# Three edits in a decoder layer: order of a DMA queue, hand-over of two PSUM banks, and a deeper pipeline for keys and values

**Profile.** One profiled execution on the slowest core, in us unless ns is written; L12 is line 12 of the kernel. 1 busy time (PEld: TensorE's weight loads), 2 busy tenths in 40 slices (PEclk: granted clock), 3 DMA queues, 4 the chain that ended last, 5 costly groups with the idle time before them and its releaser, 6 DMA issues. The chain is left out here.

```text
span 3010.2 us, 64131 instructions
## 1 busy us (share of the span) xinstructions
PE 2552.8 (85%) x21550; PEld 1721.4 (57%) x21550; DVE 2217.8 (74%) x4534; ACT 1904.7 (63%) x4303; POOL 564.1 (19%) x937
## 2 busy tenths in 40 slices
PE   4888999999999998997774399988898989889877
PEld 3677777777777777776342244444444444444444
DVE  4555667665666676664557799999998989899856
ACT  3555555554555555552443289989898989899822
POOL 1434333233434343250222000000000000000000
PEclk9999999999999999999997699999999999999989
DMA  2001010010001010000232189999999999999810
GB/s 47 8 22 22 22 23 22 19 22 7 21 22 23 22 23 22 22 12 19 74 78 59 30 166 199 198 188 205 192 197 186 198 188 198 190 192 199 183 49 13
DMA packets 931973, 269.51 MB, mean 90 GB/s; under 512 B 885300, under 2 KB 924984, under 8 KB 930872
## 3 DMA queue, kind: packets, MB, share of 16 engines
q1 hardware_dynamic: 931640, 265.20, 44.3%
HBM read 43.72 MB, written 15.08 MB: 20 GB/s over the span
## 5 line engine op out<-in xcount | busy, mean ns | idle before, releaser
L1971 DVE TENSOR_REDUCE gmax<-a_ps 128x1 f32<-128x512 f32 (+1 forms) x1664 | 1001.6, 660 | 67.0 <-PE a_ps L1868 63.0
L1946 ACT ACTIVATE prob<-e_ps,bias,a_sq 128x1024 int16<-128x1024 f32 (+1 forms) x896 | 982.3, 1098 | 75.9 <-PE e_ps L1878 75.2
L1868 PE MATMUL a_ps<-K,Q 128*128 128x512 bf16 (+1 forms) x1664 | 570.1, 380 | 14.8 <-DMA a_sq<-sq_all 13.5
L1878 PE MATMUL e_ps<-K,Q 128*128 128x512 bf16 (+1 forms) x1664 | 506.1, 380 | 77.6 <-ACT prob L1946 46.7
L920 DVE SCALAR_TENSOR_TENSOR conv<-raw,cw,conv 128x1024 f32<-128x1024 f32 x192 | 274.8, 1432 | 81.0 <-ACT conv L746 79.0
L1878 PEld LDWEIGHTS e_ps<-K,Q 128*128 128x128 bf16 x1664 | 136.5, 98 | 280.6 <-ACT prob L1946 198.6
L1894 PEld LDWEIGHTS o_ps<-V,pT 128*128 128x128 f16 (+1 forms) x6528 | 226.7, 96 | 122.7 <-issue 29.1
L1894 PE MATMUL o_ps<-V,pT 128*128 128x16 bf16 (+1 forms) x6528 | 232.8, 170 | 35.5 <-DMA pT<-prob 34.6
L441 PE MATMUL pj<-xnT,wk 128*128 128x512 f32 x512 | 240.4, 609 | 21.2 <-DMA wk<-in_L_attn_W_qkvz 11.1
L1868 PEld LDWEIGHTS a_ps<-K,Q 128*128 128x128 bf16 x1664 | 153.4, 98 | 168.0 <-DVE gmax L1971 46.5
L745 ACT COPY raw<-pj 128x512 f32<-128x512 f32 x128 | 74.7, 584 | 259.9 <-PE pj L441 259.9
(11 more groups left out here) (250 smaller groups left out, 4565.2 us busy)
## 6 DMA issues: line engine op xcount, KB each, us to landing
wk<-in_L_attn_W_qkvz SPq DMA_DIRECT2D x16, 768.0 KB, 4.7
K<-k_parts SPq DMA_DIRECT2D x16, 600.4 KB, 6.9
k_parts<-k3T SPq DMA_DIRECT2D x25, 384.0 KB, 4.2
cx<-in_ctx SPq DMA_DIRECT2D x25, 256.0 KB, 3.8
pT<-prob SPq DMA_TRANSPOSE x384, 3.9
wo<-in_L_attn_W_out SPq DMA_DIRECT2D x16, 256.0 KB, 4.9
lane_n_dram<-NT SPq DMA_DIRECT2D x256, 8.0 KB, 1.9
V<-Vq SPq DMA_DIRECT2D x16, 204.0 KB, 7.2
```

The costliest lines, as they stand in the source:

```text
L1868: nc.tensor.matmul(a_ps[(i % UNITS + k) % ARING][:, 0:ga(k).stop - ga(k).start], Q[hp][:, t * P:(t + 1) * P], K[hp][:, ga(k)], start=True, ...
L1878: last = nc.tensor.matmul(e_ps[(i + k) % 2][:, s - lo:e - lo], Q[hp][:, t * P:(t + 1) * P], K[hp][:, s:e], start=True, stop=True)
L1946: nc.scalar.activation(prob[parity(i)][:, ge(k)], e_ps[(i + k) % 2][:, 0:ge(k).stop - ge(k).start], ACT.Exp, bias=bias[parity(i)][:, 0:1], ...
L1971: nc.vector.tensor_reduce(gmax[parity(i)][:, k:k + 1], a_ps[(i % UNITS + k) % ARING][:, 0:ga(k).stop - ga(k).start], AX_X, ALU.max).then_i ...
```

**Timings so far.**

| | before |
|---|---|
| time, median of 3 | 3017.77 us |
| profiled execution: its time, its span | 3012.02 us, 3010.2 us |
| busy share PE, DVE, ACT, POOL | 85%, 74%, 63%, 19% |
| TensorE clock granted, mean | 0.95 |
| delta rule, last instruction on x_sb | ends near 1415 us |
| keys and values, first DMA to last instruction | 1422 to 1678 us |
| DVE reduction of all values (L1669), start and end | 1630.9 to 1652.5 us |
| PE turning the keys (L1538), 408 matmuls | 32.2 us busy |
| ACT cast of the keys (L1582), one | 612 ns |

**Reference program.**

```python
# delta rule, per head, over 256 tokens
state = state * jnp.exp(gt)[..., None, None]
pred = jnp.einsum('bhk,bhkv->bhv', kt, state)
delta = (vt - pred) * bt[..., None]
state = state + kt[..., None] * delta[..., None, :]
out = jnp.einsum('bhk,bhkv->bhv', qt, state)
...
# keys and values of the cross attention
kv = (cond @ Wkv + bkv).reshape(1, -1, 2, H, hd)
k, v = (kv[:, :, 0], kv[:, :, 1])
k = _fq_sym(k, axis=-1)      # per row and head: s = max|k| / 127, round(k / s) * s
v = _fq_sym(v, axis=2)       # per column, over all 6404 rows
```

**Modification.** The queue's order in the delta rule: the stores of the lanes (and the load of lane_n) stand ahead of the load of the weights of head n + 2; the return of W stays behind it. The output projection writes two PSUM banks, ob[0] and ob[1]; each is now signalled and freed by itself. In keys and values the loops are unrolled, the context has four buffers, the keys three, and cxT, the split keys and their scales more than one; a key step is turned two steps after its projection. The multiplication of the rounded keys by their scale goes from VectorE to GpSimd, and the maximum of the values is taken step by step.

```diff
             def body(n, j, par, stage, stage2):
+                if stage:
+                    load_wo(n + 1, 1 - par, True)
+                    lanes_in(n + 1, 1 - par)
                 if stage2:
                     load_wk(n + 2, par, True)
                 if stage:
-                    load_wo(n + 1, 1 - par, True)
-                    lanes(n + 1, 1 - par)
+                    lanes_out(n + 1)
...
                 for b in range(B):
+                    if b % 2 == 0:
+                        reach(pe, out_free, before - 1 + b // 2)
                     last = nc.tensor.matmul(ob[b // 2][:, b % 2, :], YT[c * HV + h][:, b, :], wo[par][:, h, :],
                                             start=True, stop=True)
-                last.then_inc(out_full, 1)
+                    if b % 2:
+                        last.then_inc(out_full, 1)
...
                 for b in range(B):
+                    if b % 2 == 0:
+                        dve.wait_ge(out_full, 2 * (n * NG + g) + b // 2 + 1)
                     rows = x_sb[:, b * NC + c, :]
                     last = nc.vector.scalar_tensor_tensor(rows, ob[b // 2][:, b % 2, :], rr[g][:, b:b + 1], rows,
                                                           ALU.mult, ALU.add)
-                last.then_inc(out_free, 1)
+                    if b % 2:
+                        last.then_inc(out_free, 1)
...
+CX_RING = 4
+K_RING = 3
+AHEAD = 2
...
+            for i in range(CX_RING + AHEAD):
+                load(i)
+            for i in range(LAST + 1):
+                if i + CX_RING + AHEAD <= LAST:
+                    load(i + CX_RING + AHEAD)
+                store(i)
...
+            turn(0)
             pe.wait_ge(w_in, 32)
+            for i in range(LAST + 3):
+                if i + 1 <= LAST:
+                    turn(i + 1)
+                if i <= LAST:
+                    project(i)
+                if i >= 2:
+                    turn_keys(i - 2)
...
+            keep_turned(0)
+            for i in range(LAST + 3):
+                if i + 1 <= LAST:
+                    keep_turned(i + 1)
                 for half in range(2):
+                    if 1 <= i <= LAST + 1:
+                        part(i - 1, half)
+                    if i >= 2:
+                        keep_keys(i - 2, half)
...
                 at(2)
                 nc.vector.tensor_reduce(a, kk, AX_X, ALU.max, apply_absolute_value=True).then_inc(done, 1)
+                dve.wait_ge(v_ready, PAIR * i + n)
+                dve.wait_ge(v_seen, 2 * i + 1)
+                nc.vector.tensor_reduce(vstep[0:rows], Vf[0:rows, PAIR * i:PAIR * i + n, :].rearrange("p c d -> p d c"), AX_X,
+                                        ALU.max, apply_absolute_value=True).then_inc(v_seen, 1)
                 at(3)
                 nc.vector.tensor_scalar(s, a, 1.0 / 127.0, 1e-8, ALU.mult, ALU.max).then_inc(done, 1)
+                dve.wait_ge(v_seen, 2 * i + 2)
+                nc.vector.tensor_tensor(vmax[0:rows], vmax[0:rows], vstep[0:rows], ALU.max).then_inc(v_seen, 1)
...
-                at(7)
-                nc.vector.tensor_tensor(kk, kk, wide(s), ALU.mult).then_inc(done, 1)
...
-            nc.vector.tensor_reduce(vmax[:], Vf[:, 0:FULL, :].rearrange("p c d -> p d c"), AX_X, ALU.max,
-                                    apply_absolute_value=True).then_inc(v_seen, 1)
...
+            def rests(i):
+
+                rows, n = rows_of(i), chunks_of(i)
+                done, before = step_of(i, 0)
+                kk, three = k[i % K_RING][0:rows, 0:n], k3[i % 2][0:rows, 0:n]
+                pool.wait_ge(done, before + 7)
+                nc.gpsimd.tensor_tensor(kk, kk, sk[i % K_RING][0:rows, 0:n].unsqueeze(3).broadcast_to([rows, n, NH, HD]),
+                                        ALU.mult).then_inc(done, 1)
+                pool.wait_ge(done, before + 9)
+                nc.gpsimd.tensor_tensor(kk, kk, three[:, :, :, 0, :], ALU.subtract).then_inc(done, 1)
+                pool.wait_ge(done, before + 11)
+                nc.gpsimd.tensor_tensor(three[:, :, :, 2, :], kk, three[:, :, :, 1, :], ALU.subtract).then_inc(done, 1)
```

More of the change, by code:

```diff
@@ L413, in _ @@
             load_wo(0, 0, False)
-            lanes(0, 0)
+            lanes_in(0, 0)
+            lanes_out(0)
             def body(n, j, par, stage, stage2):
+                if stage:
+                    load_wo(n + 1, 1 - par, True)
+                    lanes_in(n + 1, 1 - par)
                 if stage2:
@@ L1440, in phase_keys_values @@
         w_in, identb_ready = sem("wkv_in"), sem("kv_identb_ready")
-        cx_in = [sem(f"cx_in{i}") for i in range(2)]
+        cx_in = [sem(f"cx_in{i}") for i in range(CX_RING)]
         cx_full = [sem(f"cx_full{i}") for i in range(PAIR)]
@@ L1444, in phase_keys_values, with rows_of, chunks_of, step_of @@
         kv_full = [sem(f"kv_full{i}") for i in range(PAIR)]
-        k_step = [sem(f"k_step{i}") for i in range(2)]
-        v_seen = sem("v_seen")
-        v_ready = sem("v_ready")
+        k_step = [sem(f"k_step{i}") for i in range(K_RING)]
+        v_ready, v_seen = sem("v_ready"), sem("v_seen")
         kT_full, kT_read = sem("kT_full"), sem("kT_read")
         k_out = [sem(f"k_out{i}") for i in range(2)]
-        vq_step, vred, sv_full, sv_done = sem("vq_step"), sem("v_reduced"), sem("sv_full"), sem("sv_done")
+        vq_step = sem("vq_step")
+        vred, sv_full, sv_done = sem("v_reduced"), sem("sv_full"), sem("sv_done")
         block = ctx.enter_context(nc.Block())
         Q_STEPS = 12
+        LAST = STEPS
         ctx_rows = dram["ctx"].rearrange("b s d -> (b s) d")
         k_rows = k_dram.rearrange("(a r) k -> r a k", r=2 * KR)
[L1457 to L1467, removed]
+        def rows_of(i):
+            return P if i < LAST else REST
+        def chunks_of(i):
+            return PAIR if i < LAST else 1
+        def step_of(i, step):
+            return k_step[i % K_RING], Q_STEPS * (i // K_RING) + step
         @block.sync
@@ L1472, in _ @@
             sp.dma_start(bkv[:], dram["bkv"].partition_broadcast(P)).then_inc(w_in, 16)
[L1474 to L1484, removed]
-                sp.wait_ge(kT_read, 2 * i + 2)
-                sp.dma_start(k_rows[:, :, bass.ds(i * (PAIR * P), PAIR * P)], kT[par][:]).then_inc(k_out[par], 16)
@@ L1488, in body @@
[L1488 to L1504, removed]
+            def load(i):
+                ring = i % CX_RING
+                if i >= CX_RING:
+                    sp.wait_ge(cx_full[PAIR - 1], i - CX_RING + 1)
+                if i < LAST:
+                    source = ctx_rows[i * PAIR * P:(i + 1) * PAIR * P, :].rearrange("(c p) d -> p c d", p=P)
+                    sp.dma_start(cx[ring][:], source).then_inc(cx_in[ring], 16)
+                else:
+                    sp.dma_start(cx[ring][0:REST, 0, :], ctx_rows[FULL * P:KEYS, :]).then_inc(cx_in[ring], 16)
@@ new lines, in store @@
+            def store(i):
+                sp.wait_ge(kT_read, 2 * i + 2)
+                first = i * PAIR * P
+                n = PAIR * P if i < LAST else REST
+                sp.dma_start(k_rows[:, :, first:first + n], kT[i % 2][:, :, 0:n]).then_inc(k_out[i % 2], 16)
+            for i in range(CX_RING + AHEAD):
[4 more added lines that the diff above has]
+                store(i)
@@ L1506, in _ @@
+            for par in range(2):
+                sp.wait_ge(k_out[par], 16 * ((LAST + 2 - par) // 2))
         @block.tensor
@@ L1508, in _ @@
             pe.wait_ge(identb_ready, 1)
[L1510 to L1525, removed]
@@ L1527, in turn_keys, with turn @@
-            def turn_keys(i, par, before, rows=None):
-                for half in range(2):
[L1530 to L1534, removed]
+            def turn(i):
+                rows = rows_of(i)
+                pe.wait_ge(cx_in[i % CX_RING], 16 * (i // CX_RING + 1))
+                for c in range(chunks_of(i)):
+                    reach(pe, cxT_ready[c], i)
+                    for kk in range(KD):
+                        last = nc.tensor.transpose(cx_ps[c][:, kk, 0:rows], cx[i % CX_RING][0:rows, c, kk * P:(kk + 1) * P],
+                                                   ident[0:rows, 0:rows])
+                    last.then_inc(cx_full[c], 1)
@@ new lines, in project @@
+            def project(i):
+                rows = rows_of(i)
+                for c in range(chunks_of(i)):
+                    pe.wait_ge(cxT_ready[c], i + 1)
+                    reach(pe, v_ready, PAIR * i - PAIR + c + 1)
+                    for kk in range(KD):
+                        last = nc.tensor.matmul(kv_ps[c][0:rows, :], cxT[i % 2][c][:, kk, 0:rows], wkv[:, kk, :],
+                                                start=(kk == 0), stop=(kk == KD - 1))
+                    last.then_inc(kv_full[c], 1)
@@ L1535, in turn_keys @@
+            def turn_keys(i):
+                rows = rows_of(i)
+                pe.wait_ge(*step_of(i, Q_STEPS))
+                for half in range(2):
```

(146 more changed lines are left out.)

26 lines of the change are left out of this document (11 added, 15 removed).

**Outcome.** Faster: a run takes 3.3% less time than it did.

The changed kernel took 2916.88 us (median of 4, 2912.18 to 2920.47) against 3017.28 us (4 runs): ratio 0.9674, 95% interval 0.9653 to 0.9695, about 100 us or 3.3% faster.

What follows compares the result with a forecast made beforehand. Stages run one after another, each bound by its own limit, chiefly TensorE's waits in delta rule and keys and values. 50 + 15 + 45 + 16 = 126 us, from 3018 to 2892 us, 8 in 10 between 2855 and 2935 us.

Steps and rivals of the forecast that it cites:

- Lane stores ahead of the weights' load: Delta rule: GpSimd inverts about 18 us sooner, W lands roughly 15 us sooner; 50 us gained.
- I count 50 of the 59 us: Delta rule: of TensorE's 59.0 us wait for W over 14 heads, 50 us counted as gain.
- Banks handed over singly: Delta rule's output projection: separate hand-over gives back half of the 29.6 us wait for banks, 15 us.
- Deeper pipeline: Keys and values: ring of four removes the context-row wait; step 7.9 to about 6.0 us, 45 us over 25 steps.
- the limit named: Keys and values: step of about 6.0 us, close to 5.7 us of tensor work; VectorE stays under 6 us.
- Running maximum: End of keys and values: 21.6 us reduction goes, GpSimd must finish its last step first; 16 us gained.
- the sum: Whole kernel: 50 + 15 + 45 + 16 = 126 us, from 3018 to about 2892 us.
- Stages one after another: Whole kernel: stages run in sequence, so only time taken out of a stage's own limit counts.
- The strongest way to the other side: Keys and values: GpSimd passes over 2 us, step over 8 us; with slowed convolutions about 3040 us; slower 0.02.
- Its other condition: Delta rule: earlier inversions slow VectorE's convolutions by more than the wait for W is worth; part of the 3040 us case.

**Why the prediction was right, and where it was off.**

The forecast was 2892 us with a range of 2855 to 2935; 2916.88 us lies inside, and the direction was right. The main cause of the 100 us is two waits taken out: TensorE's for the block inverses W in the delta rule (59.0 us before, 3.0 us after) and its wait for context rows in keys and values (52.8 us before, none in the steady steps after). The two stages became 50 and 63 us shorter in the traces of the two kernels, and the unchanged attention 16 us longer.

- **Lane stores ahead of the weights' load: 50 us forecast.** The mechanism held in every link: stores as soon as NT is there, inversion beside the solve, its last step held by VectorE's solve, W no longer waited for. With this edit alone the delta rule was 36 to 37 us shorter than in three executions without it, which waited 53.6 to 56.0 us for W. The step that was mis-sized is "I count 50 of the 59 us": waits for VectorE grew in its place, from 5.5 to 12.0 us for the term from the state, from no row at all to 10.2 us for the gated output, and from 21.2 to 36.1 us for the banks, 32 us together. Some came back in clock: over 160 to 1240 us 10 us of it were not granted, against 26 to 29 us before. A head took 29.5 us instead of 30.2 to 30.5 us from the load of the weights to the first product with W, and 51.9 us instead of 53.2 to 53.4 us from there to the next load, so the smaller part of the gain lies where the wait had been.
- **Banks handed over singly: 15 us forecast.** This step was wrong, and it is the clearest fault. Alone, the edit made the kernel 0.31% slower (1.0031, 1.0011 to 1.0051). The output projection lies in the same stretch as the wait for W: TensorE does it and then stands until W lands, and the way to W starts at an earlier product and doesn't pass through it. The bank waits of 21.2 us vanished and the wait for W rose from 59.0 to 86.4 us. What it cost came by another way: with the projection done sooner, VectorE's convolution moved beside GpSimd's inversion, whose 390 passes took 129.6 us instead of 114.7 us, so W itself came later (read from the trace; no run moved the convolution alone). The idle times, now one of up to 9.6 us, brought more half clock, but the stretch from the first product with W to the next load of the weights was no longer for it (53.2 us a head either way). Two waits in one stretch that end in a third event are not two gains. With W on time the edit adds little: the delta rule ended at 1377.3 us without it and at 1372.3 and 1375.0 us with it. The 13 steady heads took the same (1057.9 us without it, 1058.2 and 1058.0 us with it); the gain lies behind them, in the last two heads.
- **Deeper pipeline: 45 us forecast, step 6.0 us.** The step was 5.67 us, and the loop gained 51 us (from the first DMA to VectorE's last step 208.7 us before, 157.7 us after). But the limit named was the wrong engine: TensorE has 74.5 us of work in 85 us, VectorE 84.0. The forecast had moved one VectorE pass to GpSimd as if the two were independent; two tensor_scalar passes grew from 0.27 to 0.61 us and from 0.43 to 1.26 us beside GpSimd's work. When the running maximum, 1.09 us of VectorE's work per step, was taken out, the step fell by 0.20 us only.
- **Running maximum: 16 us forecast at the end.** The end, from VectorE's last step to the next stage, fell from 46.8 to 34.8 us, 12 us. The term left out is 5.96 us in which GpSimd, with nothing to wait for, had not begun its all-reduce; before, it was hidden behind the reduction. All told the running maximum is worth 4.9 us of the stage (192.5 against 197.4 us with one reduction at the end) and nothing that the whole kernel's runs can tell.
- **What was not in the sum: the attention.** "Stages one after another" was taken to mean that the others keep their time. The attention took 1111.6 to 1120.3 us in the four kernels with the loops of keys and values and 1129.7 to 1135.8 us in the four with them written out. With the loops written out and nothing else changed, the kernel was 0.25% slower (1.0025, 1.001 to 1.0039), although keys and values were then 7 us faster. That longer code ahead is enough is shown; how it reaches the attention is not. There TensorE waits longer at single transposes, and the half clock follows a wait of some 3 us.
- **The strongest way to the other side** had GpSimd's passes over 2 us beside a busy VectorE. They took 1.06, 1.16 and 1.64 us. One of them did stretch, from 1.15 to 1.64 us, but VectorE's two tensor_scalar passes grew by more, 1.2 us a step together. Its other condition, that earlier inversions slow VectorE's convolutions, did not come true either: one took 1.42 us in the mean before and 1.31 us after, 150 to 1250 us.

In the traces, then: 65 us forecast for the delta rule and 50 measured (41 to 42 against the three later executions of the old one), 61 forecast for keys and values and 63 measured, and 16 us lost in the attention that the sum didn't have.

**What to carry to other kernels.**

In a loop, find the chain that closes the cycle before adding waits up: a wait that lies between two points of that chain is worth nothing until the chain is shorter. Work that an edit lets start sooner can come to run beside another engine's passes and stretch them, here GpSimd's on the way to W: compare the lengths of unchanged passes. A lower clock costs only where a stretch of work got longer by it. A pass moved from VectorE to GpSimd is not gone from VectorE if its tensor_scalar passes run beside it. Unrolling is paid for elsewhere too: compare the stages that were not touched.

**What the runs showed of the hardware.**

- VectorE's tensor_scalar on 128x32 took 1.11 us when it started 0.08 us after a GpSimd tensor_tensor of 1.16 us, and ended 0.03 us after it; tensor_reduce, reciprocal and tensor_tensor in the same steps kept their times (0.67, 0.35 and 0.69 us).
- GpSimd's tensor_tensor on 128x39, 0.25 and 0.26 us in the kernel before, took 1.11 and 1.25 us beside two VectorE scalar_tensor_tensor passes on 128x1024 (2.68 us together).
- GpSimd's first partition all-reduce began 5.96 us after its last pass, with its input ready.
- TensorE's granted clock stood at 0.50 after idle times of 8.73, 4.40 and 3.1 us, and was at full again about 6, 3 and 6 us after work had resumed.
- Written-out loops in one stage, and nothing else changed, went with a later, unchanged stage of 1131.9 us instead of 1111.6 to 1120.3 us.
